# Key norm of the second attention moved to GpSimd; ternary masks of w3 and w2, their sums and the key projection placed anew

## The chip, the cores and the metric

One Trainium2 chip, all 8 of its cores. Every core runs the same program on its own sequence: 128 tokens of width 256, with its own 128 context tokens; the weights are the same for all. The time is the device time of the slowest core in microseconds (us). TensorE is called PE below, VectorE DVE, ScalarE ACT, GpSimd POOL, and SyncE, which only issues transfers here, SP.

## What is computed

Four blocks in a row, each added to its input with a tanh gate. The second and the start of the third are what the change touches:

```python
def ternary_quant(w):
    s = jnp.mean(jnp.abs(w))
    return jnp.clip(jnp.round(w / s), -1.0, 1.0) * s

# block 2: FFN with ternary weights, x is (128, 256), hidden 682
h1 = einsum('bsd,hd->bsh', layernorm(x), ternary_quant(w1))
h3 = einsum('bsd,hd->bsh', layernorm(x), ternary_quant(w3))
x = x + tanh(g_ffn[0]) * einsum('bsh,dh->bsd', silu(h1) * h3, ternary_quant(w2))

# block 3: attention over the context, 32 heads of 8
q = rmsnorm(layernorm(x) @ Wq.T, per head)      # t * rsqrt(mean(t * t) + 1e-6)
k = rmsnorm(context @ Wk.T, per head)
v = context @ Wv.T
x = x + tanh(g_xattn[1]) * softmax(q k' / sqrt(8)) v
```

Block 1 (a long convolution in the form of a linear attention) stands ahead of them, block 4 (16 experts of width 176, top 4, and a shared one) behind.

## The kernel before, in words

The program is written by hand, engine by engine: each engine has one list of instructions that it runs in order, and semaphores tie the lists together. Nothing is reordered by a scheduler, so a wait holds up everything that stands behind it on its engine. Weights are loaded once into SBUF by transfers that SP issues at the start, in the order in which they are used; none of these is touched by the change.

**Ternary weights.** round(w/s) clipped to -1, 0, 1 is made without a division for w1 and w3: a *positive mask* (`tern`, 1 where w is above s/2; `above`, L609) and a *negative mask* (`lower`, -1 where w is below -s/2; `below`, L613), each for half of a weight at a time. PE multiplies by both masks and adds the products in PSUM, so no instruction merges them. The layer norm's output is split into a high and a low part in fp32r (`xh1`, `xl1`), so each half of w1 or w3 costs four pairs of matmuls (`up_part`, L890): high and low part by positive and negative mask, each pair being 384 and 298 columns. Before that, ACT takes absolute values with row sums (`magnitudes`, L420), and PE adds these up over all partitions by two small matmuls of ones (`weight_sums`, L846); DVE makes the thresholds from them (`thresholds`, L603 and L604). For w2 it goes otherwise: ACT scales by 1/s and adds a constant that rounds (L440), DVE clamps (`clamp2`, L624), ACT takes the constant away (L450). Each of the three runs twice, once for each half of 768 columns.

**FFN from the up product on.** ACT takes silu of h1 (L435), DVE multiplies it with h3 into `g` in two parts (L673), PE transposes six blocks of `g` (L915), ACT copies them as the high part `gh_f` (L444), DVE takes the rest as the low part `gl_f` (L679), and PE runs the down product, 12 matmuls of 256 columns (L924), each with one block of the high or low part and one block of the ternary w2. DVE scales the result and adds it to x1, which gives `x2` (L694), and centers it (`xc`, L567).

**Key side of the attention.** PE projects the keys between the transposes of `g` and the down product (`context_projection(0)`, L883). ACT squares them (`ksq`, L453) and copies them (`kraw`, L454), then loads the table of the exponential. DVE sums the squares of each head (`nss`, L687), and works out the inverse root by a guess from the bits and a polynomial (L688, L656 to L666), of which six instructions stand ahead of `x2` on DVE and four behind it, and multiplies `kraw` by it (L708, `kn_ready`). ACT writes the high part of the keys (`kst`, L462), POOL the low part (L392), PE transposes both (L947), and ACT copies them out (`kT`, L474).

**Query side.** PE transposes `xc` (L929), ACT and DVE copy one half each (`xr`, L457 and L700), PE projects (L935), ACT squares (`qsq`, L459), DVE sums and takes the inverse root in the same way (L710, L711, L656 to L666) and writes the parts of the queries (`qst`, `qn`, L721 and L725). The layer norm's variance comes from `bn_stats` on DVE (L698, L559, L564), and goes into the query norm as `qeps` (L705).

`keep_warm` (L823) issues matmuls of ones whose result nobody reads, in places where PE would wait. POOL raises to the power -0.5 for the three layer norm roots that have one column each (`rsqrt`, L369).

## Time and profile before

| | us |
|---|---|
| median of 3 runs | 84.76 (84.70 to 84.78) |
| the profiled execution | 84.79 |
| its span on the slowest core, first to last instruction | 83.0 |
| spans of the 8 cores | 82.2 to 83.0 |
| PE busy, DVE busy, ACT busy, POOL busy | 73.8, 40.9, 40.8, 8.1 |

So 1.8 us of the profiled execution lie outside its span. The granted clock of TensorE is 1.000 on core 7, the slowest, and at least 0.997 on the others: it stays at the 2.4 GHz level. Times below are those of core 7, counted from its first instruction. The FFN begins at about 16 us, `x2` is made at 28 us, the attention ends at about 45 us, and the experts take the rest.

### The profile page before, as it was taken

What the parts mean: (1) busy time and instruction counts of PE and PEld (TensorE: products, weight loads), DVE (VectorE), ACT (ScalarE), POOL (GpSimd) and SP (SyncE); (2) the same over time, 40 slices, a digit from 0 to 9 for tenths busy, and PEclk for the clock granted to TensorE, in tenths of its full rate; (3) what the DMA queues carried; (4) which work ended last, traced back from release to release, by engine and by line L of the source; (5) the groups of instructions that cost most, each with busy time, mean ns of one, the idle gap of its engine ahead of it and who ended that gap; (6) DMA issues with size and microseconds to landing.
All of it is one profiled execution on the core that took longest, in us unless ns stands there. A gap on an engine that the chain in (4) does not pass through costs nothing.

```text
span 83.0 us, 1479 instructions; the slowest of 8 cores (82.2 to 83.0 us)
## 1 busy us (share of the span) xinstructions
PE 73.8 (89%) x545; PEld 58.3 (70%) x545; DVE 40.9 (49%) x130; ACT 40.8 (49%) x89; POOL 8.1 (10%) x25
## 2 busy tenths in 40 slices
PE   4997969999887696789999999999999999999950
PEld 4986638999667584665579866676777777679830
DVE  0435966999293887995019556423143222233020
ACT  6366059584689616549873224524335243626200
POOL 6075025040000003000000200000000000000000
...
GB/s 31 179 172 303 270 251 293 361 337 295 353 336 369 323 331 341 326 336 331 340 319 285 35 0 0 0 0 0 0 8 0 0 0 0 0 0 0 0 0 63
DMA packets 3462, 13.67 MB, mean 165 GB/s; under 512 B 384, under 2 KB 1024, under 8 KB 2688
## 3 DMA queue, kind: packets, MB, share of 16 engines
...
q8 instruction: 4, 0.07, 0.3%
...
HBM read 13.45 MB, written 0.13 MB: 164 GB/s over the span
## 4 chain that ended last, share of the span: by engine, by line
PE 76%; DVE 12%; ACT 5%; issue 3%; DVEq 0%; ACTq 0%
PE ps L1016 24%; PE ps L823 13%; PE ps L1042 13%; PE ps L890 5%; PE ps L831 3%; PE ps L1032 3%; PE ps L837 3%; PE ps L978 3%; PE ps L969 2%; ACT tern L450 2%; DVE queries L737 2%; DVE tapped L572 1%; PE ps L846 1%; PE ps L935 1%; ACT gh_f L444 1%
## 5 line engine op out<-in xcount | busy, mean ns | idle before, releaser
L1016 PE MATMUL ps<-wpair,xr 128*128 128x352 f32 x64 | 20.2, 461 | 0.0
L1016 PEld LDWEIGHTS ps<-wpair,xr 128*128 128x128 f32 x64 | 11.6, 190 | 5.3
L823 PE MATMUL ps<-ones 128*128 128x128 f32 x88 | 13.8, 310 | 1.7 <-DVE ones L575 1.1
L823 PEld LDWEIGHTS ps<-ones 128*128 128x128 f32 x88 | 12.4, 220 | 2.1 <-DVE ones L575 1.1
L1042 PE MATMUL ps<-wpair,gt 128*128 128x256 f32 x44 | 10.8, 379 | 0.0
L1042 PEld LDWEIGHTS ps<-wpair,gt 128*128 128x128 f32 x44 | 8.2, 190 | 2.0
L773 DVE TENSOR_TENSOR pr<-ps,s 128x352 f32<-128x352 f32 x8 | 4.2, 524 | 10.5 <-PE ps L1016 10.5
L512 ACT ACTIVATE sg<-pr,rs3sq 128x352 f32<-128x352 f32 x8 | 4.7, 589 | 8.1 <-DVE pr L773 8.1
L783 DVE TENSOR_TENSOR gg<-sg,prob 128x352 f32<-128x352 f32 x8 | 4.2, 525 | 7.1 <-ACT sg L512 6.9
L572 DVE TENSOR_TENSOR tapped<-ps,toe 128x512 f32<-128x512 f32 (+6 forms) x11 | 5.7, 584 | 3.1 <-PE ps L831 3.1
L522 ACT COPY gt<-ps 128x384 f32<-128x384 f32 (+1 forms) x8 | 3.6, 451 | 5.9 <-PE ps L1032 5.9
L506 ACT COPY s<-ps 128x352 f32<-128x352 f32 x8 | 3.6, 453 | 3.6 <-PE ps L1016 3.6
L488 ACT ACTIVATE pexp<-ps 128x512 f32<-128x512 f32 x8 | 4.5, 598 | 1.3 <-PE ps L969 1.0
L420 ACT ACTIVATE tern<-wf 128x682 fp32r<-128x682 f32 (+1 forms) x6 | 4.7, 786 | 0.0
L831 PEld LDWEIGHTS ps<-xc,keys 32*128 32x128 f32 x64 | 3.0, 220 | 1.6 <-DVE tapped L572 1.1
L831 PE MATMUL ps<-xc,keys 32*128 32x256 f32 (+7 forms) x64 | 3.5, 359 | 0.7 <-ACT skip L416 0.7
L369 POOL TENSOR_TENSOR rstd<-var,nhalf 128x1 f32<-128x1 f32 x3 | 2.1, 691 | 17.2 <-DVE var L564 13.5
L1032 PE MATMUL ps<-pk,gg 128*128 128x128 f32 x22 | 3.7, 273 | 0.0
L1032 PEld LDWEIGHTS ps<-pk,gg 128*128 128x128 f32 x22 | 2.9, 141 | 0.9 <-issue 0.2
L978 PE MATMUL ps<-pexp,vz 128*32 128x128 f32 x64 | 3.2, 283 | 0.1
L969 PE MATMUL ps<-queries,kT 64*128 64x256 f32 x16 | 2.8, 368 | 0.4 <-DVE queries L737 0.4
L742 DVE RECIPROCAL rden<-ps 128x36 f32<-128x36 f32 x1 | 0.4, 382 | 4.9 <-PE ps L991 4.9
(163 smaller groups left out, 107.9 us busy)
## 6 DMA issues: line engine op xcount, KB each, us to landing
wpair<-in_pairs SPq DMA_DIRECT2D x6, 1088.0 KB, 24.5
...
```

Source lines behind the costliest of these rows:

```text
L420: nc.scalar.activation(tern[w][:, half_of(w, h)], wraw_f[w][:, half_of(w, h)], ACT.Abs, accum_out=asum[:, w, h:h + 1]).then_inc(abs_done, 1)
L488: nc.scalar.activation(pexp[p % PBUF], score_banks(p), ACT.Exp, scale=float(AD) ** -0.5).then_inc(exp_done, 1)
L512: nc.scalar.activation(sg[c % 2], pr[c % 2], ACT.Silu, scale=rs3sq).then_inc(sg_done, 1)
L572: nc.vector.tensor_tensor(tapped[:, g0:g1, OFF[b]:OFF[b] + SPAN[b]], ps[:, bank + g0:bank + g1, at:at + SPAN[b]], toe[:, g0:g1, 0:SPAN[b]] ...
L773: nc.vector.tensor_tensor(pr[c % 2], hbank(c, 1)[:, 0:C2], s1[c % 2], ALU.mult).then_inc(pr_done, 1)
L823: nc.tensor.matmul(ps[:, bank, 0:cols].rearrange("p (r n) -> p r n", n=P), ones, ones.unsqueeze(1).broadcast_to([P, cols // P, P]), start= ...
L831: last = nc.tensor.matmul(ps[:, PART_BANK[part] + i, at:at + SPAN[b]], keys[rows, b].rearrange("p a s -> p (a s)"), xc[0][rows, SB * b:D], ...
L969: last = nc.tensor.matmul(score_banks(p)[:, r], kT[tile, p, :], queries[tile, p], start=True, stop=True, tile_position=(2 * 32 * r, 0), sk ...
L978: last = nc.tensor.matmul(pv_at[32 * c:32 * (c + 1), p // VS, :], vz[:, 4 * p + c, :], pexp[p % PBUF][:, c // 2, c % 2, :], start=p == 0, ...
L1016: last = nc.tensor.matmul(hbank(c, w)[:, 0:HE if c == SHARED else C2], a, b, start=n == 0, stop=n == len(terms[w]) - 1)
L1032: last = nc.tensor.transpose(gbank(c)[:, j * P:(j + 1) * P], src[:, at:at + P], ident)
L1042: last = nc.tensor.matmul(moe_acc, a, b, start=c == 0 and n == 0, stop=c == STEPS - 1 and n == len(terms) - 1, skip_group_check=True)
```

## The change

- **w3, second half:** a new helper `both` makes the negative mask first, waits for it, and then one `scalar_tensor_tensor` makes (w > s/2) + negative mask, that is the finished ternary weight. PE multiplies by this one instead of two masks: 2 pairs of matmuls instead of 4.
- **w2, first half:** two masks in the manner of w1, made by `above(2, 0)` ahead of `g` and by `below(2, 0)` behind it; ACT's scaling and rounding and DVE's clamp of this half are gone. PE's down product takes 3 blocks by 2 masks by 2 parts, and 3 blocks by 1 by 2 for the second half: 18 matmuls instead of 12.
- **Sums:** PE adds up w3's magnitudes ahead of the up product of w1 instead of in the middle of it, and w2's between w1 and w3 instead of in the middle of w3.
- **Key projection:** its two matmuls stand one ahead of each group of three transposes of `g`, instead of both behind them.
- **Down product:** ordered by part and mask, each piece with a wait of its own.
- **Key norm:** POOL does it: three additions for the sum of 8 squares, a scale, a power of -0.5 on 32 columns, and the multiplication of the keys.
- **Variance of x2:** ACT takes it as a sum of squares of `xc` with an accumulator; `bn_stats`, `bn_aggr` and the polynomial for the keys leave DVE.
- **`fscale`** is made ahead of `g`; `keep_warm` runs 4 instead of 5 behind the down product, and 1 instead of 2 ahead of the query projection.

DVE from the third mask of w3 to `x2`, before (`tern_161` and `lower_152` are w3's masks, `wf_159` is w2):

```order
L609 TENSOR_SCALAR tern_161<-wf_158,half_mean 128x682
L613 TENSOR_SCALAR lower_152<-wf_158,neg_half 128x682
L648 TENSOR_SCALAR fs_a<-rstd_82,half_mean,tgate 128x1
L618 RECIPROCAL inv_97<-ps 128x1
L619 TENSOR_SCALAR half_mean<-ps 128x1
L673 TENSOR_TENSOR g<-ps,sil 128x384
L673 TENSOR_TENSOR g<-ps,sil 128x298
L624 TENSOR_SCALAR wf_159<-wf_159 128x768 x2
L679 TENSOR_TENSOR gl_f<-ps,gh_f 128x384 x2
L684 TENSOR_SCALAR fscale<-fs_a,half_mean 128x1
L687 TENSOR_REDUCE nss_109<-ksq 128x32
L688 TENSOR_SCALAR nrv_111<-nss_109 128x32
```

The same stretch of DVE after the change (`tern_162` and `lower_152` are w3's, `tern_163` and `lower_153` w2's):

```order
L627 TENSOR_SCALAR lower_152<-wf_159,neg_half 128x682 x2
L634 SCALAR_TENSOR_TENSOR tern_162<-wf_159,half_mean,lower_152 128x682
L664 TENSOR_SCALAR fs_a<-rstd_82,half_mean,tgate 128x1
L666 RECIPROCAL inv_97<-ps 128x1
L617 TENSOR_SCALAR neg_half<-ps 128x1
L618 TENSOR_SCALAR half_mean<-ps 128x1
L669 TENSOR_SCALAR fscale<-fs_a,half_mean 128x1
L623 TENSOR_SCALAR tern_163<-wf_160,half_mean 128x768
L694 TENSOR_TENSOR g<-ps,sil 128x384
L694 TENSOR_TENSOR g<-ps,sil 128x298
L627 TENSOR_SCALAR lower_153<-wf_160,neg_half 128x768
L640 TENSOR_SCALAR wf_160<-wf_160 128x768
```

One mask of w3 became a `scalar_tensor_tensor` that comes after both negative masks; `fscale` and the first mask of w2 moved in front of `g`, one clamp became a mask, and behind the low parts (`gl_f`, then `x_62`) the key norm is gone.

POOL from its last pads (`gg_s`, `vz`, `g`) over the root of the FFN's layer norm (`rstd_82`) to that of the last one (`rstd_84`), before:

```order
L383 MEMSET gg_s 128x80
L386 MEMSET vz 128x3x4 x2
L386 MEMSET vz 128x2x4
L389 MEMSET g 128x86
L369 TENSOR_TENSOR rstd_82<-var_78,nhalf 128x1
L392 TENSOR_TENSOR kst<-kraw,kst 128x32x8
L369 TENSOR_TENSOR rstd_84<-var_80,nhalf 128x1
```

and the same stretch of POOL after, from that root on:

```order
L371 TENSOR_TENSOR rstd_82<-var_78,nhalf 128x1
L396 TENSOR_TENSOR ksq<-ksq 128x32x4
L398 TENSOR_TENSOR ksq<-ksq 128x32x2
L400 TENSOR_TENSOR nss_109<-ksq 128x32
L402 TENSOR_SCALAR nrv_111<-nss_109 128x32
L404 TENSOR_TENSOR nry_113<-nrv_111,nhalf 128x32
L406 TENSOR_TENSOR kraw<-kraw,nry_113 128x256
L408 TENSOR_TENSOR kst<-kraw,kst 128x32x8
L371 TENSOR_TENSOR rstd_84<-var_80,nhalf 128x1
```

Six instructions of the key norm stand ahead of the low part of the keys (`kst`) on POOL.

PE behind the up product, before, to the third matmul of the down product:

```order
L890 MATMUL ps<-lower_152,xl_88 128x298
L915 MATMUL ps<-pk,g 128x128 x6
L883 MATMUL ps<-ctxp 128x256 x2
L924 MATMUL ps<-tern_162,gh_f 128x256
L924 MATMUL ps<-tern_162,gl_f 128x256
L924 MATMUL ps<-tern_162,gh_f 128x256
```

and after, to the keep-warm ahead of the transposes of `xc`:

```order
L895 MATMUL ps<-tern_162,xl_88 128x298
L926 MATMUL ps<-ctxp 128x256
L931 MATMUL ps<-pk,g 128x128 x3
L926 MATMUL ps<-ctxp 128x256
L931 MATMUL ps<-pk,g 128x128 x3
L935 MATMUL ps<-tern_163,gh_f 128x256 x3
L935 MATMUL ps<-lower_153,gh_f 128x256 x3
L935 MATMUL ps<-tern_163,gl_f 128x256 x3
L935 MATMUL ps<-lower_153,gl_f 128x256 x3
L935 MATMUL ps<-tern_163,gh_f 128x256 x3
L935 MATMUL ps<-tern_163,gl_f 128x256 x3
L826 MATMUL ps<-ones 128x128 x4
```

The key projection's two matmuls (`ctxp`) are split around the transposes of `g`, and the down product reads w2's first half as `tern_163` and `lower_153`, its second as `tern_163` alone.

The diff, cut to its core:

```diff
@@ gpsimd, behind rsqrt(1, 2)
+            pool.wait_ge(k_taken, 1)
+            kr = kraw.rearrange("p (h d) -> p h d", d=AD)
+            kq = ksq.rearrange("p (h d) -> p h d", d=AD)
+            nc.gpsimd.tensor_tensor(kq[:, :, 0:4], kq[:, :, 0:4], kq[:, :, 4:8], ALU.add).then_inc(kss_done, 1)
+            pool.wait_ge(kss_done, 1)
+            nc.gpsimd.tensor_tensor(kq[:, :, 0:2], kq[:, :, 0:2], kq[:, :, 2:4], ALU.add).then_inc(kss_done, 1)
+            pool.wait_ge(kss_done, 2)
+            nc.gpsimd.tensor_tensor(nss[0], kq[:, :, 0], kq[:, :, 1], ALU.add).then_inc(kss_done, 1)
+            pool.wait_ge(kss_done, 3)
+            nc.gpsimd.tensor_scalar(nrv[0], nss[0], 1.0 / AD, RMS_EPS, ALU.mult, ALU.add).then_inc(kss_done, 1)
+            pool.wait_ge(kss_done, 4)
+            nc.gpsimd.tensor_tensor(nry[0], nrv[0], nhalf.broadcast_to([P, AH]), ALU.pow).then_inc(kss_done, 1)
+            pool.wait_ge(kss_done, 5)
+            nc.gpsimd.tensor_tensor(kr, kr, nry[0].unsqueeze(2).broadcast_to([P, AH, AD]), ALU.mult).then_inc(kn_ready, 1)
             pool.wait_ge(khi_done, 1)
@@ scalar
-            for h in range(2):
-                c = half_of(2, h)
-                nc.scalar.activation(wraw_f[2][:, c], wraw_f[2][:, c], ACT.Identity, bias=round_up, scale=inv2).then_inc(units_ready, 1)
+            c = half_of(2, 1)
+            nc.scalar.activation(wraw_f[2][:, c], wraw_f[2][:, c], ACT.Identity, bias=round_up, scale=inv2).then_inc(units_ready, 1)
...
-            for h in range(2):
-                c = half_of(2, h)
-                act.wait_ge(clamped, h + 1)
-                nc.scalar.activation(tern[2][:, c], wraw_f[2][:, c], ACT.Identity, bias=round_down).then_inc(tern2_ready, 1)
-            act.wait_ge(kproj_done, 1)
+            act.wait_ge(clamped, 1)
+            nc.scalar.activation(tern[2][:, c], wraw_f[2][:, c], ACT.Identity, bias=round_down).then_inc(tern2_ready, 1)
+            act.wait_ge(kproj_done, 2)
...
+            act.wait_ge(xc_ready, 3)
+            nc.scalar.activation(xsq, xc[2], ACT.Square, accum_out=ssq).then_inc(ssq_done, 1)
             act.wait_ge(q_done, 1)
@@ vector
+            def both(w, h):
+                c = half_of(w, h)
+                below(w, h)
+                dve.wait_ge(below_done, 2 * w + h + 1)
+                nc.vector.scalar_tensor_tensor(tern[w][:, c], wraw_f[w][:, c], half_mean[:, w:w + 1], lower[w][:, c].bitcast(F32),
+                                               ALU.is_gt, ALU.add).then_inc(above_done, 1)
...
-            for h in range(2):
-                above(1, h)
-                below(1, h)
+            above(1, 0)
+            below(1, 0)
+            both(1, 1)
             nc.vector.tensor_scalar(fs_a, rstd[1], half_mean[:, 1:2], tgate[:, 2:3], ALU.mult, ALU.mult).then_inc(fs_ready, 1)
-            inverse2()
+            dve.wait_ge(asum_done, 3)
+            nc.vector.reciprocal(inv2, ps[:, SUM_BANK, 2:3])
+            thresholds(2)
+            dve.wait_ge(fs_ready, 1)
+            nc.vector.tensor_scalar(fscale, fs_a, half_mean[:, 2:3], 4.0, ALU.mult, ALU.mult).then_inc(fs_ready, 1)
+            above(2, 0)
...
-            clamp2(0)
-            clamp2(1)
+            below(2, 0)
+            clamp2()
...
+            dve.wait_ge(ssq_done, 2)
+            link(nc.vector.tensor_scalar(var[2], ssq, 1.0 / D, LN_EPS * D * D, ALU.mult, ALU.add))
             nc.vector.tensor_scalar(qeps, var[2], RMS_EPS, None, ALU.mult)
@@ tensor
+            weight_sums(1)
             pe.wait_ge(xh1_done, 1)
...
+            weight_sums(2)
+            pe.wait_ge(above_done, 3)
...
+            pe.wait_ge(above_done, 4)
+            up_part(1, 1, xh1, t3)
+            up_part(1, 1, xl1, t3, final=True)
...
+            pe.wait_ge(s_wkv, 16)
             for i in range(2):
+                nc.tensor.matmul(ps[:, KV_BANK, 0:D], ctoken[:, i, :], wkv[:, i, 0:D], start=i == 0,
+                                 stop=i == KD - 1).then_inc(kproj_done, 1)
                 pe.wait_ge(g_ready, i + 1)
...
+            pe.wait_ge(gh_done, 1)
+            pe.wait_ge(above_done, 5)
+            down_part(0, gh_f, t2, first=True)
+            pe.wait_ge(below_done, 5)
+            down_part(0, gh_f, n2)
+            pe.wait_ge(gl_done, 1)
+            down_part(0, gl_f, t2)
+            down_part(0, gl_f, n2)
+            pe.wait_ge(gh_done, 2)
+            pe.wait_ge(tern2_ready, 1)
+            down_part(1, gh_f, t2)
+            pe.wait_ge(gl_done, 2)
+            down_part(1, gl_f, t2, final=True).then_inc(down_done, 1)
+            keep_warm(3, 4)
```

## Rows read from the trace of the kernel before

**Rows 1.** The page's head: span of the slowest core, and the range of all eight.

```profile
span 83.0 us, 1479 instructions; the slowest of 8 cores (82.2 to 83.0 us)
```

**Rows 2.** Chain that ended last, in order of time: start us, us, what.

```profile
22.43 0.57 DVE g L673
23.70 0.86 ACT gh_f L444 x2
24.56 1.66 ACT tern L450 x2
26.49 0.27 ACT kraw L454
...
28.20 0.50 DVE x L694 x2
31.97 0.65 DVE nrv L711
```

**Rows 3.** Timeline of PE, 20 to 27 us: start, length, instruction, idle before it.

```profile
20.97 0.56 PE L890 MATMUL ps<-tern,xh 128*128 128x384 f32 x2
21.37 0.48 PE L890 MATMUL ps<-tern,xl 128*128 128x384 f32 x2
22.00 0.48 PE L890 MATMUL ps<-lower,xl 128*128 128x384 f32 x2
23.14 0.85 PE L915 MATMUL ps<-pk,g 128*128 128x128 f32 x6 [0.66 <-DVE g L673]
23.82 1.03 PE L883 MATMUL ps<-ctxp 128*128 128x256 f32 x4
...
26.96 0.28 PE L924 MATMUL ps<-tern,gl_f 128*128 128x256 f32 x1
```

**Rows 4.** Timeline of DVE, 17 to 28 us.

```profile
17.93 0.21 DVE L643 TENSOR_SCALAR rs<-rstd,half_mean 128x1 f32<-128x1 f32 x1
18.20 0.16 DVE L603 TENSOR_SCALAR neg_half<-ps 128x1 f32<-128x1 f32 x1
19.92 0.57 DVE L613 TENSOR_SCALAR lower<-wf,neg_half 128x682 fp32r<-128x682 f32 x1
20.40 0.27 DVE L648 TENSOR_SCALAR fs_a<-rstd,half_mean,tgate 128x1 f32<-128x1 f32 x1
...
27.23 0.18 DVE L688 TENSOR_SCALAR nrv<-nss 128x32 f32<-128x32 f32 x1
```

**Rows 5.** Groups of DVE by form, 0 to 50 us: busy us, mean ns.

```profile
L752 DVE SCALAR_TENSOR_TENSOR x<-att,tgate,x 128x256 f32<-128x256 f32 x1 | 0.5, 483 | 0.0
L572 DVE TENSOR_TENSOR tapped<-ps,toe 128x768 f32<-128x768 f32 x1 | 0.9, 946 | 0.0
```

**Rows 6.** Timeline of ACT, 24 to 35 us.

```profile
24.44 0.95 ACT L450 ACTIVATE tern<-wf,round_down 128x768 fp32r<-128x768 f32 x1
26.77 1.28 ACT L455 ACT_TABLE_LOAD   x1
29.61 0.27 ACT L457 COPY xr<-ps 128x128 f32<-128x128 f32 x1 [1.35 <-PE ps L929]
31.38 0.70 ACT L462 CAST kst<-kraw 128x256 fp32r<-128x256 f32 x2
33.40 0.59 ACT L474 CAST kT<-ps 128x512 fp32r<-128x512 f32 x1 [0.88 <-PE ps L947]
34.63 0.69 ACT L481 CAST qst<-qst 128x128 fp32r<-128x128 f32 x2 [0.65 <-DVE qst L721]
```

**Rows 7.** POOL: the power of line 369 (min/median/max ns), and its timeline.

```profile
L369 POOL TENSOR_TENSOR rstd<-var,nhalf x3: 548/595/929, 4.2 to 46.0; 128x1 f32<-128x1 f32 x3
11.91 0.73 POOL L380 TENSOR_TENSOR skip<-skip,ctxm 128x256 f32<-128x256 f32 x1 [4.49 <-ACT skip L416]
12.72 0.73 POOL L382 TENSOR_TENSOR x0p<-skip,x 128x256 f32<-128x256 f32 x1
31.85 0.72 POOL L392 TENSOR_TENSOR kst<-kraw,kst 128x256 fp32r<-128x256 f32 x1 [13.96 <-ACT kst L462]
```

More of the change, by code:

```diff
@@ L207, in build @@
         n1, n3 = [i.rearrange("p (k c) -> p k c", k=KD) for i in lower]
+        lower.append(place("lower2", HB // 2 * D, F32R))
+        n2 = lower[2].rearrange("p (j d) -> p j d", j=HB // 2)
         plan["at"] = later
@@ L681, in _ @@
                                         gh_f[:, half * i:half * (i + 1), :].bitcast(F32), ALU.subtract).then_inc(gl_done, 1)
-            dve.wait_ge(fs_ready, 1)
-            dve.wait_ge(half_ready, 3)
-            nc.vector.tensor_scalar(fscale, fs_a, half_mean[:, 2:3], 4.0, ALU.mult, ALU.mult).then_inc(fs_ready, 1)
-            dve.wait_ge(k_taken, 1)
-            link(nc.vector.tensor_reduce(nss[0], ksq.rearrange("p (h d) -> p h d", d=AD), AX.X, ALU.add))
-            nc.vector.tensor_scalar(nrv[0], nss[0], 1.0 / AD, RMS_EPS, ALU.mult, ALU.add).then_inc(kss_done, 1)
-            dve.wait_ge(kss_done, 1)
-            link(guess(0))
-            square_guess(0)
+            dve.wait_ge(fs_ready, 2)
             dve.wait_ge(down_done, 1)
-            dve.wait_ge(fs_ready, 2)
             link(nc.vector.scalar_tensor_tensor(x2, ffn_acc, fscale, x1, ALU.mult, ALU.add, accum_out=xsum[1]))
             center(2, x2)
-            mark(horner(0, 3))
-            nc.vector.bn_stats(stats[2], x2).then_inc(stats_done, 1)
             dve.wait_ge(xcT_done, 2)
             nc.vector.tensor_copy(xr2[:, 1, :], ps[:, LN2_BANKS[1], 0:P]).then_inc(xr2_dve, 1)
-            aggregate(2)
-            settle()
-            link(horner(0, 2))
-            link(horner(0, 1), variance(2))
+            dve.wait_ge(ssq_done, 2)
+            link(nc.vector.tensor_scalar(var[2], ssq, 1.0 / D, LN_EPS * D * D, ALU.mult, ALU.add))
             nc.vector.tensor_scalar(qeps, var[2], RMS_EPS, None, ALU.mult)
-            link(horner(0, 0))
-            kr = kraw.rearrange("p (h d) -> p h d", d=AD)
-            nc.vector.tensor_tensor(kr, kr, head_scale(0), ALU.mult).then_inc(kn_ready, 1)
             dve.wait_ge(qsq_done, 1)
@@ L892, in up_part @@
                         last.then_inc(up_done, 1)
[L894 to L908 removed]
+            pe.wait_ge(above_done, 1)
+            up_part(0, 0, xh1, t1, first=True)
+            pe.wait_ge(below_done, 1)
+            up_part(0, 0, xh1, n1)
+            pe.wait_ge(xl1_done, 1)
+            up_part(0, 0, xl1, t1)
+            up_part(0, 0, xl1, n1)
+            pe.wait_ge(above_done, 2)
+            up_part(0, 1, xh1, t1)
+            up_part(0, 1, xl1, t1)
+            pe.wait_ge(below_done, 2)
+            up_part(0, 1, xh1, n1)
+            up_part(0, 1, xl1, n1, final=True)
+            weight_sums(2)
+            pe.wait_ge(above_done, 3)
+            up_part(1, 0, xh1, t3, first=True)
+            up_part(1, 0, xl1, t3)
+            pe.wait_ge(below_done, 3)
+            up_part(1, 0, xh1, n3)
+            up_part(1, 0, xl1, n3)
+            pe.wait_ge(above_done, 4)
+            up_part(1, 1, xh1, t3)
+            up_part(1, 1, xl1, t3, final=True)
             half = HB // 2
             pe.wait_ge(half_ready, 3)
+            pe.wait_ge(s_wkv, 16)
             for i in range(2):
+                nc.tensor.matmul(ps[:, KV_BANK, 0:D], ctoken[:, i, :], wkv[:, i, 0:D], start=i == 0,
+                                 stop=i == KD - 1).then_inc(kproj_done, 1)
                 pe.wait_ge(g_ready, i + 1)
@@ L916, in _, with down_part @@
                 last.then_inc(gT_done, 1)
-            pe.wait_ge(s_wkv, 16)
-            context_projection(0).then_inc(kproj_done, 1)
-            for b in range(HB):
-                if b % half == 0:
-                    pe.wait_ge(tern2_ready, b // half + 1)
-                    pe.wait_ge(gl_done, b // half + 1)
-                for n, part in enumerate((gh_f, gl_f)):
-                    last = nc.tensor.matmul(ffn_acc, part[:, b, :], t2[:, b, :], start=b == 0 and n == 0, stop=b == HB - 1 and n == 1)
-            last.then_inc(down_done, 1)
-            keep_warm(3, 5)
+            def down_part(i, part, masks, first=False, final=False):
+                for b in range(half * i, half * (i + 1)):
+                    last = nc.tensor.matmul(ffn_acc, part[:, b, :], masks[:, b % half if masks is n2 else b, :], start=first and b == 0,
+                                            stop=final and b == HB - 1)
+                return last
+            pe.wait_ge(gh_done, 1)
[12 more added lines that the diff above has]
+            keep_warm(3, 4)
             pe.wait_ge(xc_ready, 3)
@@ L931, in _ @@
             pe.wait_ge(s_small, 16)
-            keep_warm(3, 2)
+            keep_warm(3, 1)
             for k in range(KD):
```

33 lines of the change are left out of this document (7 added, 26 removed).

## Prediction

> **What bounds the kernel now.** Start with the span: 83.0 us on the slowest core, in an execution that took 84.79 us [rows 1], so 1.79 us lie around it; the median of the three runs is 84.76. Then read the chain that ended last in order of time, because the share of busy time says nothing about which wait counts. Between 22 and 32 us it goes [rows 2]: the product `g` on DVE (22.43), the high part `gh_f` on ACT (23.70), the last rounding of w2 on ACT (24.56), the copy of the keys `kraw` on ACT (26.49), the key norm's instructions on DVE, and only then `x2` (28.20). The reader is to see two things. First, the down product is not what `x2` waits for: its last matmul starts at 26.96 and is 0.28 long [rows 3], so it is over at 27.24, and `x2` comes 0.96 later, because the first six instructions of the key norm stand ahead of it on DVE. Second, the down product itself waits for ACT, which takes w2's two halves one after the other. From `x2` on, the query side is a chain of single steps that moves as a block: whatever `x2` gains, the end gains, unless the keys or ACT come late.
>
> **The up product.** w3's second half takes 2 pairs of matmuls instead of 4. A pair in the stream costs 22.00 - 21.37 over two, 0.31 us; a pair behind the small sums costs 21.37 - 20.97 = 0.40 [rows 3]. The sums are moved, not removed, and one break in the stream goes, because w3's sums now stand in front of the first pair. PE therefore ends 2 x 0.31 + 0.09 = 0.71 earlier: its last pair starts at 21.29, and as `g` followed that pair by 0.43 (22.43 - 22.00), PE would let it start at 21.72.
>
> DVE is later than that. Before, the four masks of w3 end at 20.49, at a pitch of 0.49 (17.93 to 20.40 holds them and the thresholds) [rows 4]. The third now ends at 20.00. The thresholds followed the instruction in front by 0.27 (18.20 - 17.93); the sum they wait for now comes before the up product, so between 0 and 0.2 of this goes, and I take 0.1: 19.90. Then comes the new three-operand instruction on 682 columns. No row has it at this size. A two-input product of 768 columns takes 0.946, the same kind of instruction on 256 takes 0.483 [rows 5]; scaled down from the first it is 0.84 to 0.95, and if it ran at a mask's rate 0.57. I take 0.88, near the first: end at 20.80. Behind it stand `fs_a` (0.27 [rows 4]), the reciprocal, two thresholds and `fscale`, for which I estimate 0.6 together, then the first mask of w2, on 768 columns 0.57 x 768/682 = 0.64. `g` starts at about 21.87. So DVE, not PE, sets it, **0.56 earlier** than before; a wrong three-operand cost moves this one for one between PE's 21.72 and 21.94.
>
> **Transposes and key projection.** Six transposes took 23.82 - 23.14 = 0.68, and the projection 1.03 [rows 3]. Its first matmul (0.51) now hides in PE's wait for `g`, and costs nothing while `g` comes 0.5 after the up product, as here. Its second stands in front of the second group of transposes and is paid: `g`'s first part ends at 22.43, three transposes run from 22.57 to 22.91, the matmul to 23.42, three transposes to 23.76, 0.06 before their old end. Nearly all that `g` gained is given away here. ACT's two high parts took 0.86 from 23.70 [rows 2]; now they end at about 24.5.
>
> **Rounding of w2 and down product.** ACT rounds one half instead of two; each costs 0.95, 0.83 at their pitch (24.56 to 26.21 is two) [rows 2, 6]. It ends at 25.3 instead of 26.21, **0.91 earlier**. Before that, PE has done 12 of its now 18 matmuls: the masks of w2's first half are ready at 21.9 and 23.4, the parts of `g` at 23.6 and 24.3, and 12 times 0.11 end at 25.2 (the old 12 go from 25.4 to 26.96 and their pitch is 0.11 to 0.15). So the six additional ones lie in PE's old wait. Six are left: 25.35 + 5 x 0.113 + 0.28 = 26.20.
>
> **x2.** With no key norm in front it follows at 26.26 instead of 28.20: **1.94 us earlier**. Of that, 0.9 come from the key norm leaving DVE (28.20 to 27.30, where the old down product would allow it) and 1.04 from the ternary part. What is late next:
> ACT's table load. `kraw` ends 0.91 earlier, at 25.85, and the table load (1.28) and its dummy are through at 27.35, while the copy `xr`, at 29.61 before, is due at 27.67 [rows 6]. It stays 0.3 clear. The square for the variance stands between this copy and `qsq` and fits in the 1.2 us between them. One keep-warm less there gives at most 0.1, taken as nothing, since the copies, not PE, set that point.
>
> **The key norm on POOL.** It starts when `kraw` is there, at 25.85. The low part of the keys, 256 columns with two inputs, takes 0.72, as do the two others of that size, and a dependent one follows after 0.08 (11.91 + 0.73 to 12.72) [rows 7]. Additions on 128, 64 and 32 columns, the scale on 32 and the multiplication on 256 lie between 1.44 (all time per column) and 3.6 (all of it fixed). With a fixed part of 0.15, an estimate between zero and the 0.55 that one column of the power takes, they are 0.44, 0.30, 0.22, 0.22 and 0.72, together 1.90, and six handovers 0.48. The keys are normed at 28.23 + P, with P for the power on 32 columns.
> When are they needed? ACT took the high part at 31.38 before, which is now 29.44. Behind it ACT had 34.63 - 33.99 = 0.64 to spare after the first `kT` [rows 6]. So P may be **up to 1.85 us** at no cost, and each further 1 us costs 1 us; at 3.8 all the gain is gone. P is the one large unknown. Only the power on one column is in the trace, 0.548 and 0.595, and 0.929 where DVE's masks ran beside it [rows 7]. If almost all of that is fixed, P is about 0.6; if 0.40 of it is per column, P is 0.15 + 32 x 0.40 = 12.95. I take a value between 1 and 1.8, nearer to the low end, because the columns are independent, but this is a choice, not a reading.
> The Trainium skill (GPSIMD Engine Reference, Elementwise: side-by-side cycle accounting) gives about 2.6 cycles per element for two inputs; as an estimate by it, 32 columns would add 0.07 us, and the sum would stand as made. The 0.55 us for one column says already that the power is no such operation.
>
> **Sum.** 84.79 - 1.94 = 82.85; 0.1 for POOL and DVE getting in each other's way (next part): 82.95; the median lay 0.03 under the profiled execution: **82.9 us**.
>
> **Rivals.**
> *The power is slow (ends slower).* One mechanism: POOL works the power column by column, ACT waits for the normed keys with everything of the attention queued behind that wait (`kT`, the parts of `qst`), and PE's query transposes wait for ACT. It decides from P = 3.8 us, 0.11 per column. At the full price of one column it costs 12.95 - 1.85 = 11.1 us: 94.0. For it speaks the size of the one-column price, against it that part of it must be fixed.
> *The power is in between,* 1.85 to 3.7 us: 83.0 to 84.6.
> *POOL holds DVE up.* In the rows, DVE's step for `nrv` on 32 columns takes 0.18 when alone [rows 4] and 0.65 when POOL's low part runs beside it, from 31.97 until just after POOL's end at 32.57 [rows 2, 7]. That stall of 0.46 is on the chain today and moves along with it. New is that the centering of `x2`, now at 26.79, meets POOL's second and third additions. It can cost from nothing to the longest of the additions, 0.44, which gives 83.3; I have put in 0.1. The dependence is on where POOL's instructions fall, so the 0.46 may also vanish (82.4), should the keys' low part come later.
> The Trainium skill (SBUF — State Buffer, Who interferes with whom) says that VectorE in a two-port mode and GpSimd shut each other out for a whole instruction. The 0.65 against 0.18 agrees with it. Taken to its end it speaks against the change, since a long power would then hold back small steps of DVE too.
> *Only half of it comes.* If ACT's or DVE's part of the ternary work gains nothing, the down product ends at 27.24 as before and `x2` follows it: 84.79 - 0.90 = 83.9. Against it stands that one whole rounding leaves ACT's chain; I count it into the in-between case. No change at all would need P at 3.6 to 4.0.
>
> **Chances.** Forecast 0.48 (82.4 to 83.2), POOL holding DVE up 0.11 (83.2 to 83.6), the in-between cases 0.13 (83.0 to 84.6), no change 0.04, the slow power 0.24 (85.0 to 94.0). About 0.2% is what a measurement of this kernel can tell from no change. So faster 0.72, same 0.04, slower 0.24. The range must take in a first piece of the slow case, 0.04 up to 85.8, to hold 0.8, and reaches down to 82.3 for the vanished stall.
>
> **What would show it.** `g` near 21.9, the last rounding of w2 ending near 25.3, `x2` near 26.3 with no key norm before it on DVE; the power's row on POOL (under 1.85 us or not); the high part of the keys starting right behind `qsq`, which means that the keys were in time, or idle time on ACT ahead of it, released by POOL. The three-operand instruction should read 0.84 to 0.95 us, the centering of `x2` 0.35 unless POOL holds it. The forecast is wrong if the power is above 1.85 us, or if the second projection matmul or ACT puts `x2` behind 26.6.

## The result, and the profile of the changed kernel

| | before | after |
|---|---|---|
| median, us | 84.70 (84.61 to 84.79, 10 runs) | 88.37 (88.02 to 89.47, 9 runs) |
| the profiled execution | 84.79 | 88.62 |
| its span | 83.0 | 86.8 |

The change makes the kernel slower, 1.0426 times as long (95% interval 1.0411 to 1.0442), 3.67 us. The forecast was 82.9. Single runs in which the cores of one half of the chip ran clearly longer, or which lay over 1.5% above the fastest of their kernel, are left out of all ratios, but not of the medians and ranges: one of after (89.47), one of e1 (87.55), two of e5 (89.53 and 89.54), and one each of the kernel before beside e5 to e8 (85.98) and beside e9 and e10 (85.96).

The head of the page (span, busy time, and of its 40 slices POOL and PE's granted clock), for [rows 1]:

```profile
span 86.8 us, 1470 instructions; the slowest of 8 cores (85.3 to 86.8 us)
PE 75.6 (87%) x543; PEld 60.2 (69%) x543; DVE 39.4 (45%) x119; ACT 39.4 (45%) x89; POOL 15.6 (18%) x31
...
PEclk9999999999999998555999999999999999999999
```

POOL is busy for 15.6 us instead of 8.1, and three slices of the clock line read 5: for about 6.5 us TensorE's clock is at the 1.2 GHz level. Before, it stayed at 2.4 GHz.

The chain that ended last, in order of time (start, us, what), around the place of [rows 2]:

```profile
24.64 0.84 ACT tern L463
...
26.08 0.47 POOL ksq L396
...
27.70 5.45 POOL nry L404
...
34.18 0.41 ACT kst L476
...
35.17 1.94 PE ps L973 x8
37.11 1.71 PE ps L826 x8
```

`x2` has left the chain. It now goes from the last rounding of w2 into POOL, stays there for 7.8 us, 5.45 of them in the one power, and comes back through ACT to PE, which then works off three blocks of 8 matmuls at 1.7 to 1.9 us each: the transposes of the keys (L973), keep-warm (L826), and, from 38.82, the transposes of the queries (L980). PE needs the low part of the keys too, which POOL writes behind ACT's first half of the high part: it runs from 34.35 to 35.07 and is the last to end before PE starts at 35.17, although the profile names ACT. The waits of the same stretch (engine and line, waited for: us in total, times, longest) name the same two steps:

```profile
PE ps L973 <- ACT kst L476: 4.8, 1, 4.8
ACT kst L476 <- POOL kraw L406: 3.9, 1, 3.9
```

The timelines (start, length, instruction, idle before it) show both halves of the prediction. PE, which answers to [rows 3]:

```profile
21.64 0.48 PE L895 MATMUL ps<-tern,xl 128*128 128x384 f32 x2
...
29.35 1.03 PE L886 MATMUL ps<-ctxp 128*128 128x256 f32 x4
35.17 1.94 PE L973 MATMUL ps<-pk,kst 128*128 128x128 f32 x8 [4.79 <-ACT kst L476]
...
40.46 0.91 PE L995 MATMUL ps<-queries,kT 64*128 64x256 f32 x6
```

DVE, for [rows 4]:

```profile
14.70 0.48 DVE L647 SCALAR_TENSOR_TENSOR x<-ps,tgate,x0p 128x256 f32<-128x256 f32 x1 [0.31 <-PE ps L840]
...
20.20 0.93 DVE L634 SCALAR_TENSOR_TENSOR tern<-wf,half_mean,lower 128x682 fp32r<-128x682 f32 x1
...
22.21 0.92 DVE L694 TENSOR_TENSOR g<-ps,sil 128x384 f32<-128x384 f32 x2
...
26.66 0.48 DVE L705 SCALAR_TENSOR_TENSOR x<-ps,fscale,x 128x256 f32<-128x256 f32 x1 [1.43 <-PE ps L935]
...
27.18 0.35 DVE L581 TENSOR_SCALAR xc<-x,xsum 128x256 f32<-128x256 f32 x1
...
30.70 0.18 DVE L677 TENSOR_SCALAR nry<-nrv 128x32 int32<-128x32 int32 x1
...
31.23 0.18 DVE L683 TENSOR_TENSOR nrv<-nrt,nrv 128x32 f32<-128x32 f32 x1
...
33.48 0.51 DVE L728 TENSOR_TENSOR qst<-qn,qst 128x128 fp32r<-128x128 f32 x1
```

ACT, for [rows 6]:

```profile
24.53 0.94 ACT L463 ACTIVATE tern<-wf,round_down 128x768 fp32r<-128x768 f32 x1
...
26.02 1.28 ACT L467 ACT_TABLE_LOAD   x1
...
28.07 0.27 ACT L469 COPY xr<-ps 128x128 f32<-128x128 f32 x1 [0.55 <-PE ps L955]
...
33.87 0.71 ACT L476 CAST kst<-kraw 128x256 fp32r<-128x256 f32 x2 [3.93 <-POOL kraw L406]
```

POOL, for [rows 7]:

```profile
26.08 0.46 POOL L396 TENSOR_TENSOR ksq<-ksq 128x128 f32<-128x128 f32 x1 [7.88 <-ACT kraw L466]
26.62 0.30 POOL L398 TENSOR_TENSOR ksq<-ksq 128x64 f32<-128x64 f32 x1
27.00 0.25 POOL L400 TENSOR_TENSOR nss<-ksq 128x32 f32<-128x32 f32 x1
27.33 0.28 POOL L402 TENSOR_SCALAR nrv<-nss 128x32 f32<-128x32 f32 x1
27.70 5.43 POOL L404 TENSOR_TENSOR nry<-nrv,nhalf 128x32 f32<-128x32 f32 x1
33.21 0.63 POOL L406 TENSOR_TENSOR kraw<-kraw,nry 128x256 f32<-128x256 f32 x1
```

**How to compare them.** The step that makes x1, the FFN's input, starts at 14.70 here and at 14.38 before, and it moves with each execution (14.25 to 15.41 in the profiles below), the same code notwithstanding. So the reader takes distances: from x1 to `x2`, where the ternary part and DVE's key norm lie, and from `x2` to the first product of queries and keys (L995, before L969), where the keys are waited for. The two rows of the kernel before that [rows 2] don't hold are, from its timelines of DVE and PE:

```profile
14.38 0.48 DVE L631 SCALAR_TENSOR_TENSOR x<-ps,tgate,x0p 128x256 f32<-128x256 f32 x1 [0.31 <-PE ps L837]
...
36.42 0.50 PE L969 MATMUL ps<-queries,kT 64*128 64x256 f32 x4
```

Before: 28.20 - 14.38 = 13.82 and 36.42 - 28.20 = 8.22. After: 26.66 - 14.70 = 11.96 and 40.46 - 26.66 = 13.80. The change **gains 1.86 us ahead of `x2` and loses 5.58 us behind it**; the sum, 3.72, is the measured 3.67 to within 0.05. From that product to the end the spans leave 46.3 us after and 46.6 before, so nothing is lost there.

PE's clock, in the stretch (columns: stretch, its length, busy us of PE, PEld, DVE, ACT, POOL with instructions, granted clock, DMA share, GB/s):

```profile
32.00:34.00 2.00, 0.00 (x0) 0.00 (x0) 1.88 (x8) 0.13 (x1) 1.76 (x2) 1.00 0.94 311
34.00:36.00 2.00, 0.83 (x4) 0.86 (x5) 0.00 (x0) 0.97 (x5) 0.72 (x1) 0.57 0.98 343
36.00:38.00 2.00, 2.00 (x12) 2.00 (x11) 0.00 (x0) 1.47 (x4) 0.00 (x0) 0.50 1.03 357
...
42.00:44.00 2.00, 2.00 (x38) 1.03 (x30) 0.03 (x1) 1.89 (x5) 0.00 (x0) 1.00 0.92 324
```

PE does nothing between 30.4 and 35.2. The clock is at 1.00 up to 34.25 and at 0.50 from 34.5 on, so it falls while PE still waits, 0.7 to 0.9 us before its next work; it stays there until 41 and is back at 1.00 from 41.25. The eight transposes of the keys, 1.06 us in the kernel before (at 32.68), take 1.94.

### The profile page after: what moved, and what is told of

It is laid out like the page before. It is cut to its first block, busy times and chain, and to the rows that moved or that the text cites. A ratio compares the mean times of both kernels' runs of the same rounds, so it can differ in the third digit from the quotient of the medians.

```text
span 86.8 us, 1470 instructions; the slowest of 8 cores (85.3 to 86.8 us)
## 1 busy us (share of the span) xinstructions
PE 75.6 (87%) x543; PEld 60.2 (69%) x543; DVE 39.4 (45%) x119; ACT 39.4 (45%) x89; POOL 15.6 (18%) x31
## 3 DMA queue, kind: packets, MB, share of 16 engines
HBM read 13.45 MB, written 0.13 MB: 156 GB/s over the span
## 4 chain that ended last, share of the span: by engine, by line
PE 73%; POOL 9%; ACT 5%; DVE 4%; DMA 3%; issue 3%; DVEq 0%; POOLq 0%; ACTq 0%
PE ps L1042 23%; PE ps L1068 12%; PE ps L826 9%; POOL nry L404 6%; PE ps L895 5%; DMA x<-in_x 3%; PE ps L834 3%; PE ps L1058 3%; PE ps L840 3%; PE ps L1004 3%; PE ps L995 2%; PE ps L973 2%; PE ps L980 2%; DVE tapped L586 1%; ACT pexp L502 1%
## 5 line engine op out<-in xcount | busy, mean ns | idle before, releaser
L826 PE MATMUL ps<-ones 128*128 128x128 f32 x84 | 14.2, 325 | 1.6 <-DVE ones L589 1.0
L826 PEld LDWEIGHTS ps<-ones 128*128 128x128 f32 x84 | 12.9, 235 | 2.0 <-DVE ones L589 1.0
L973 PE MATMUL ps<-pk,kst 128*128 128x128 f32 x8 | 1.9, 424 | 4.8 <-ACT kst L476 4.8
L404 POOL TENSOR_TENSOR nry<-nrv,nhalf 128x32 f32<-128x32 f32 x1 | 5.4, 5434 | 0.1
L973 PEld LDWEIGHTS ps<-pk,kst 128*128 128x128 f32 x8 | 1.6, 224 | 5.2 <-ACT kst L476 5.2
L740 DVE TENSOR_TENSOR queries<-ps,pk 128x256 fp32r<-128x256 f32 x8 | 2.7, 412 | 5.3 <-PE ps L980 5.3
```

The source lines that it names most:

```text
L404: nc.gpsimd.tensor_tensor(nry[0], nrv[0], nhalf.broadcast_to([P, AH]), ALU.pow).then_inc(kss_done, 1)
L826: nc.tensor.matmul(ps[:, bank, 0:cols].rearrange("p (r n) -> p r n", n=P), ones, ones.unsqueeze(1).broadcast_to([P, cols // P, P]), start= ...
L973: last = nc.tensor.transpose(ps[:, r, j * P:(j + 1) * P], flat[:, b * P:(b + 1) * P], ident)
```

## The experiments

The ratio of each is to the kernel before, in runs on the same chip (medians 85.07 for e1 to e4, 84.82 for e5 to e8, 84.69 for e9 and e10). The last two columns are the distances explained above, from the profiled execution.

The distances are those of the slowest core. Where it isn't typical the text says so: e4's 8.39 is 8.15 to 8.22 on its seven other cores, and the 13.80 of after is 13.45 to 13.81 over all of its cores.

| run | median, us (range) | ratio (95%) | x1 to `x2` | `x2` to queries by keys |
|---|---|---|---|---|
| before | 84.70 | 1 | 13.82 | 8.22 |
| after | 88.37 (88.02 to 89.47) | 1.0426 (1.0411 to 1.0442) | 11.96 | 13.80 |
| e1, power on 8 columns | 83.92 (83.36 to 87.55) | 0.9818 (0.9756 to 0.9881) | 11.95 | 8.27 |
| e2, PE kept busy | 86.63 (86.15 to 87.06) | 1.0156 (1.0099 to 1.0214) | 11.97 | 11.30 |
| e3, ternary part alone | 84.04 (83.77 to 84.62) | 0.9877 (0.9814 to 0.9940) | 12.76 | 8.20 |
| e4, power on DVE | 83.07 (82.97 to 84.00) | 0.9759 (0.9709 to 0.9808) | 11.95 | 8.39 |
| e5, key norm on POOL alone | 89.41 (89.22 to 89.54) | 1.0510 (1.0440 to 1.0580) | 12.90 | 13.81 |
| e6, e4 with w3 in two masks | 83.85 (83.36 to 84.37) | 0.9873 (0.9823 to 0.9923) | 12.46 | 8.34 |
| e7, e4 with the key projection behind | 82.89 (82.79 to 83.98) | 0.9784 (0.9732 to 0.9835) | 12.15 | 8.22 |
| e8, e4 with w2 rounded | 83.58 (83.45 to 83.84) | 0.9847 (0.9807 to 0.9888) | 12.66 | 8.16 |
| e9, key norm on DVE, spread | 82.61 (82.46 to 82.79) | 0.9757 (0.9731 to 0.9783) | 12.15 | 7.75 |
| e10, e7 again beside e9 | 83.02 (82.95 to 83.24) | 0.9808 (0.9781 to 0.9835) | 12.09 | 8.16 |

Because the chips differ a little, a time that an expectation names is best compared with the ratio times 84.70: 83.2, 86.0, 83.7, 82.7 and 89.0 for e1 to e5, all inside the ranges expected, and 83.6, 82.9 and 83.4 for e6 to e8, of which the last is 0.1 below its range.

**e1: the power on 8 of its 32 columns** (the scales of the other 24 are set to 1 beforehand). The theory is that the power's price is per column and that this one instruction is the whole loss; the rival is that POOL's key norm as such, its handovers and its share of SBUF, is too slow.

```diff
-            nc.gpsimd.tensor_tensor(nry[0], nrv[0], nhalf.broadcast_to([P, AH]), ALU.pow).then_inc(kss_done, 1)
+            nc.gpsimd.tensor_tensor(nry[0][:, 0:8], nrv[0][:, 0:8], nhalf.broadcast_to([P, 8]), ALU.pow).then_inc(kss_done, 1)
```

> The changed kernel with POOL's power on 8 of the 32 columns; the other 24 scales of the keys are left at 1, so the output is not the reference's. Theory A (the power's length is the whole trouble): it read 5.43 us for 32 columns and 0.55 for one, 0.157 per column, so 8 should take about 1.65 us; that is inside the 1.85 us that the prediction allowed, the high part of the keys follows qsq at once, PE stays at its upper clock and the time is 82.9 (82.5 to 83.3). Theory B (the moved masks and the split key projection cost as much as they give): the time stays at 84.5 or more. Theory C (POOL beside DVE costs): between them, with DVE steps of 0.6 us instead of 0.2 behind qsq.

From its timeline of all engines:

```profile
28.40 1.65 POOL L405 TENSOR_TENSOR nry<-nrv,nhalf 128x8 f32<-128x8 f32 x1
...
30.80 0.71 ACT L477 CAST kst<-kraw 128x256 fp32r<-128x256 f32 x2 [0.15 <-POOL kraw L407]
...
31.28 0.72 POOL L409 TENSOR_TENSOR kst<-kraw,kst 128x256 fp32r<-128x256 f32 x1 [0.52 <-ACT kst L477]
...
31.41 0.63 DVE L678 TENSOR_SCALAR nry<-nrv 128x32 int32<-128x32 int32 x1
...
32.10 1.06 PE L974 MATMUL ps<-pk,kst 128*128 128x128 f32 x8 [1.02 <-ACT kst L477]
```

The power took 1.65. With 0.55 for one column [rows 7] and 5.43 for 32, the price is 0.157 us per column from 1 to 8 ((1.65 - 0.55) / 7) and again from 8 to 32 ((5.43 - 1.65) / 24), with 0.39 that is fixed. On all eight cores it reads 1.65 or 1.66, and 5.43 or 5.44 in after, e2 and e5. ACT waits for POOL by 0.15 only, the distance behind `x2` is 8.27, 0.05 more than before, and the whole loss is gone: 0.9818 of 84.70 is 83.2, and with it goes the rival. Ahead of the queries' transposes PE still waits 0.40 for DVE, so the keys weren't even the last to come.

**e2: PE kept busy while it waits.** Is the loss only the power's length, or does the drop of the clock cost something of its own?

```diff
             context_projection(1).then_inc(vproj_done, 1)
+            keep_warm(3, 20)
```

> The changed kernel with 20 keep-warm matmuls on PE behind the value projection, in the 4.8 us in which it now waits for the keys. Nothing else is touched, so the power still takes 5.43 us. Theory A1 (part of the loss is PE's clock, which fell to half in that wait and stayed there for the transposes of keys and queries and the keep-warm between them, 1.9, 1.7 and 1.7 us in the trace): the granted clock stays at 1.0, the transposes of the keys take about 1.0 us, and the time falls by 2 to 2.8 us, to 85.6 to 86.4. Theory A2 (the clock doesn't matter, ACT and DVE set the pace there): it stays within 0.3 us of 88.4.

Its PE timeline, and its clock:

```profile
30.17 4.63 PE L826 MATMUL ps<-ones 128*128 128x128 f32 x40
35.14 1.06 PE L974 MATMUL ps<-pk,kst 128*128 128x128 f32 x8 [0.34 <-issue]
...
36.93 1.05 PE L981 MATMUL ps<-pk,qst 128*128 128x128 f32 x8
37.91 0.64 PE L996 MATMUL ps<-queries,kT 64*128 64x256 f32 x4
```

```profile
34.00:38.00 4.00, 3.67 (x34) 3.38 (x32) 0.65 (x2) 2.40 (x9) 0.72 (x1) 1.00 1.01 319
```

The keys come no earlier, 35.14 against 35.17. But now the clock is at 1.00 throughout, the three blocks take 1.05 to 1.06 each, and from the keys' first transpose to the product it is 2.77 instead of 5.29. The kernel is faster than after by 0.0270 of 84.70, **2.3 us**, thanks to 40 matmuls that compute nothing (2.50 by the distances). The interval of e2's ratio is 0.5 us to each side, but its cores agree: 11.29 to 11.32 behind `x2`, against 13.45 to 13.81 on those of after. So the lower clock is 2.2 to 2.5 us of the loss by core, 2.50 on the slowest, and with the clock kept up the change would have lost 1.3 (0.0156 x 84.70).

**e3: the ternary part alone,** the key norm put back on DVE where it was.

```diff
@@ gpsimd
-            nc.gpsimd.tensor_tensor(kq[:, :, 0:4], kq[:, :, 0:4], kq[:, :, 4:8], ALU.add).then_inc(kss_done, 1)
...
@@ vector, ahead of x2
+            link(nc.vector.tensor_reduce(nss[0], ksq.rearrange("p (h d) -> p h d", d=AD), AX.X, ALU.add))
+            nc.vector.tensor_scalar(nrv[0], nss[0], 1.0 / AD, RMS_EPS, ALU.mult, ALU.add).then_inc(kss_done, 1)
+            dve.wait_ge(kss_done, 1)
+            link(guess(0))
+            square_guess(0)
```

> The changed kernel with the key norm back on DVE as it was before, six instructions ahead of x2 and the rest behind it; masks, sums, key projection, down product and the variance on ACT stay as changed. Theory A: kraw comes 0.9 us earlier, so the six instructions end 0.9 to 1.1 us earlier and x2 with them, at about 27.2 instead of 28.2; time 83.7 (83.4 to 84.0). Theory B (the ternary part gains nothing): 84.5 or more. The difference to e1 is what the key norm costs where it stands on DVE, about 0.8 us.

x1 to `x2` is 12.76, 1.06 shorter than before, where 0.9 to 1.1 was expected; the time follows (0.9877, 1.04 us).

**e5: the other half alone,** POOL's key norm in the kernel before, with nothing of the ternary part: the lines on POOL as in the diff of the change, and on DVE the keys' sum of squares, guess, polynomial and multiplication gone.

> The kernel before with one part of the change alone: the key norm on POOL, power included. The ternary part, the sums, the key projection and the variance are as before. Theory A: x2 comes at 27.3, as the old down product allows, but the keys need 7.8 us on POOL from kraw (26.8) and are normed at about 34.6, 1.1 us later than in the changed kernel, and PE's clock falls in the wait as it did there; time 89.4 (88.9 to 89.9). That is 4.6 us over before, and it shows that the key norm alone carries the whole loss. Theory B (part of the loss is in the ternary part): 88.0 or less.

`x2` comes 13.82 - 12.90 = 0.92 earlier and the distance behind it is 13.81, as in after (13.80). The two halves are separable: 1.06 (e3) and 0.92 (e5) would be 1.98 ahead of `x2`, of which 1.86 come together. The clock falls here too (0.50 in the windows 36 to 40 us), so it isn't the ternary part that brings it.

**e4: the gain without the power.** POOL keeps the sums of squares and the two 256-column steps, DVE works out the inverse root by the polynomial, in its idle time behind the centering.

```diff
@@ gpsimd
-            pool.wait_ge(kss_done, 4)
-            nc.gpsimd.tensor_tensor(nry[0], nrv[0], nhalf.broadcast_to([P, AH]), ALU.pow).then_inc(kss_done, 1)
@@ vector
             center(2, x2)
+            dve.wait_ge(kss_done, 4)
+            link(guess(0))
+            square_guess(0)
             dve.wait_ge(xcT_done, 2)
             nc.vector.tensor_copy(xr2[:, 1, :], ps[:, LN2_BANKS[1], 0:P]).then_inc(xr2_dve, 1)
+            for n in (3, 2, 1):
+                link(horner(0, n))
+            horner(0, 0).then_inc(kss_done, 1)
```

> The changed kernel, with POOL adding up the squares and multiplying the keys, and DVE taking the inverse root by its guess and polynomial, behind the centering of x2, in the pauses of the query chain; the whole computation. Nine small DVE steps of 0.2 us need about 1.9 us between 27.5 and 29.9, where the changed kernel leaves DVE idle for 1.8 us. Theory A: x2 stays at 26.3 to 26.6, the keys are normed about 0.7 us after the last step and just in time, the clock stays up, and the time is 83.0 (82.6 to 83.5), under both kernels. If the steps delay the query chain instead, 83.5 to 84.0.

All of the gain ahead of `x2` stays (11.95), and behind it the distance is near that of before (8.39). One DVE step is still held beside POOL's low part of the keys. Here it is L675, by 0.76 - 0.18 = 0.58. Before, it was L711, which took 0.65 [rows 2]; the same instruction, L718 below, takes 0.24, so it was held by 0.41:

```profile
30.48 0.24 DVE L718 TENSOR_SCALAR nrv<-nss,qeps 128x32 f32<-128x32 f32 x1
...
30.75 0.73 POOL L406 TENSOR_TENSOR kst<-kraw,kst 128x256 fp32r<-128x256 f32 x1 [0.51 <-ACT kst L474]
...
30.76 0.76 DVE L675 TENSOR_SCALAR nry<-nrv 128x32 int32<-128x32 int32 x1
```

L675 on 32 columns takes 0.18 elsewhere (30.70 in the DVE rows of after); here it ends just after POOL's instruction. On the seven other cores it also starts within 0.01 us of POOL's instruction, but takes 0.18, and the two-input step behind it (L679) is held instead, 0.60 in place of 0.19, while POOL's takes 0.77.

**e6: how much the three-operand mask of w3 is worth** (e4, with w3's second half as two masks again).

```diff
-            both(1, 1)
+            above(1, 1)
+            below(1, 1)
...
@@ tensor
+            pe.wait_ge(below_done, 4)
+            up_part(1, 1, xh1, n3)
+            up_part(1, 1, xl1, n3, final=True)
```

> The kernel of e4 with w3's second half as two masks again, four pairs of matmuls in place of two. DVE is done 0.4 us sooner with the masks but PE needs 0.63 us more, so g should start at about 22.7 instead of 22.26 and the end move by 0.4 to 0.5: 83.5. If the three-operand instruction gives away what PE saves, it stays within 0.15 us of e4.

x1 to `x2` grows by 0.51, the time by 0.97 in ratios, 0.0114 of 84.70, and by 0.46 in the two distances together (0.58 on the middle core); the intervals hold all of these. So the instruction does not give away what PE saves.

**e8: the two masks of w2** (e4, with the first half rounded by ACT again).

```diff
-            above(2, 0)
...
-            below(2, 0)
-            clamp2()
+            clamp2(0)
+            clamp2(1)
```

> The kernel of e4 with both halves of w2 rounded by ACT and clamped by DVE, as before, 12 matmuls in the down product. ACT's chain is 0.83 us longer: the last rounding ends at about 26.3 instead of 25.5 and kraw 0.9 us later, so x2 comes 0.5 to 0.8 later and the keys 0.9 later: 83.8 (83.5 to 84.1). This is the price of the rounding that the two masks take away.

x1 to `x2` grows by 0.71, and 0.23 of it come back behind `x2` (8.16 against 8.39), so 0.48 are left; but this is e4's slowest core, on the middle core it is 0.67, and in ratios 0.0088, 0.75. PE waits for ACT's rounding again, 1.49 us:

```profile
24.27 1.76 ACT L464 ACTIVATE tern<-wf,round_down 128x768 fp32r<-128x768 f32 x2
...
25.35 0.60 PE L941 MATMUL ps<-tern,gh_f 128*128 128x256 f32 x3 [1.49 <-ACT tern L464]
```

**e7: the key projection behind the transposes** (e4, undoing its split).

```diff
...
             for i in range(2):
-                nc.tensor.matmul(ps[:, KV_BANK, 0:D], ctoken[:, i, :], wkv[:, i, 0:D], start=i == 0,
-                                 stop=i == KD - 1).then_inc(kproj_done, 1)
                 pe.wait_ge(g_ready, i + 1)
...
+            context_projection(0).then_inc(kproj_done, 1)
```

> The kernel of e4 with both matmuls of the key projection behind the six transposes, as before. The prediction said that the split gives away about 0.4 us between g and the second high part. Theory A: the high part comes 0.4 us sooner, but the projection (1.0 us) now stands in front of the down product's 18 matmuls on PE, which become the limit, and x2 comes 0.1 to 0.2 us later: 83.2. Theory B (PE has the time): x2 comes 0.4 us earlier, 82.7.

`x2` comes 0.20 later, and the distance behind it is 0.17 shorter; 20.37 against e4's 20.34 in sum. On the middle core it is 20.35 against 20.15, and the ratios differ by 0.0025, 0.21 us, in the same direction but inside their intervals. So the split gives at most some 0.2 us here, and that isn't shown; it costs nothing. With the projection behind, PE runs without a break to its last matmul of the down product, with it between, ACT is the one that sets the end.

**e9: a version without POOL in the norm.** If POOL's 256-column steps hold DVE up, the norm belongs on DVE entirely, with four short instructions ahead of `x2` (they fit into its wait for the down product), the rest in the gaps behind the centering; DVE writes the keys' high part itself, so that POOL's low part falls ahead of the query's root and not into it. **e10** is e7 again, on the same chip.

```diff
@@ vector, ahead of x2 (against e7)
+            link(nc.vector.tensor_reduce(nss[0], ksq.rearrange("p (h d) -> p h d", d=AD), AX.X, ALU.add))
+            nc.vector.tensor_scalar(nrv[0], nss[0], 1.0 / AD, RMS_EPS, ALU.mult, ALU.add).then_inc(kss_done, 1)
+            dve.wait_ge(kss_done, 1)
+            link(guess(0))
+            mark(nc.vector.tensor_tensor(nrt[0], nry[0], nry[0], ALU.mult))
...
@@ behind the centering
+            kr = kraw.rearrange("p (h d) -> p h d", d=AD)
+            nc.vector.tensor_tensor(kst[:, :, 0, :].bitcast(F32R), kr, head_scale(0), ALU.mult).then_inc(kss_done, 1)
+            dve.wait_ge(kss_done, 2)
+            nc.vector.tensor_tensor(kr, kr, head_scale(0), ALU.mult).then_inc(kn_ready, 1)
```

> The kernel of e7 with the key norm on DVE alone: sum of squares, guess and its square in DVE's 1.1 us of idle time ahead of x2, the rest behind the centering, the high part of the keys written by DVE as well, so that POOL's low part (0.72 us) can run at about 29.7 to 30.4 beside DVE's sum of squares for the queries. Theory A: in e4 and e7 POOL's low part held one small DVE step of the query root for 0.76 and 0.58 us instead of 0.18; moved in front of it, the stall goes and the time falls by 0.3 to 0.5 below e10. Theory B (the stall is not POOL's doing, or it moves to the next step): within 0.1 us of e10.

> The kernel of e7 again, as the control of e9 on the same chip: 82.9 (82.7 to 83.1).

Timelines of all engines, of e9 and of e10:

```profile
26.40 0.48 DVE L698 SCALAR_TENSOR_TENSOR x<-ps,fscale,x 128x256 f32<-128x256 f32 x1
...
29.63 0.72 POOL L395 TENSOR_TENSOR kst<-kraw,kst 128x256 fp32r<-128x256 f32 x1 [11.87 <-DVE kraw L711]
...
30.44 0.18 DVE L664 TENSOR_SCALAR nry<-nrv 128x32 int32<-128x32 int32 x1
```

```profile
30.61 0.76 POOL L406 TENSOR_TENSOR kst<-kraw,kst 128x256 fp32r<-128x256 f32 x1 [0.52 <-ACT kst L474]
...
30.81 0.58 DVE L675 TENSOR_SCALAR nry<-nrv 128x32 int32<-128x32 int32 x1
```

In e10 the first step of the query's root takes 0.58 beside POOL, in e9 it takes 0.18, with POOL's step over at 30.35. e9 changes more than the place of POOL's step, so the steps around have to be compared: from `x2` to the start of this one it is 4.04 us in both runs, to the start of the next 4.26 in e9 and 4.66 in e10, and the 0.40 is still there at the first product (7.75 against 8.16). It is the measured difference too: 82.61 against 83.02, 0.41. e9 is the lowest median of all, 2.1 us under before; against e4, whose ratio is the same 0.976 with a wider interval, it can't be called faster, against its own control it can.

## Why the prediction was wrong

**The failed step is the power's price:** "I take a value between 1 and 1.8, nearer to the low end, because the columns are independent, but this is a choice, not a reading." It measured 5.43. Both ends of the bracket were far off, at 0.6 and 12.95; the nearest row gave one column at 0.55, of which 0.157 are per column, the rest fixed. The rival *the power is slow* had the mechanism right, ACT waiting for the normed keys with the rest queued behind, and its 85.0 to 94.0 holds the time; the price lies beyond its point of decision, 3.8 us or 0.11 per column, which no run tests. It was given 0.24, and its 94.0 was scaled from 0.40 per column. That its range holds 88.37 is in part luck, because the clock, below, was no part of it.

**The second miss is "each further 1 us costs 1 us".** By that rule 5.43 would have cost 5.43 - 1.85 = 3.58 and the kernel would have come out at 82.95 + 3.58 = 86.5, near e2's 1.0156 x 84.70 = 86.0 and not near 88.37. The loss behind `x2`, 5.58, is made of three parts by the distances: 0.05 for POOL's norm with a power of 1.65 (e1), 11.30 - 8.27 = 3.03 for the power, and 13.80 - 11.30 = 2.50 for the clock (e2). The 3.03 is below 3.58; with it fits that in e1 PE still waits 0.40 for the queries and DVE is held 0.45 at L678, which a longer power first fills. The 2.50 was in none of the terms: behind a wait of 4.8 us PE ran at half its clock, and three blocks of eight matmuls stood on the chain, one of them a keep-warm that stands behind the wait and is itself paid at half the clock (1.7 us in the chain).
The Trainium skill (TensorE: Matmul & The Clock Gate, Part 1) says that the array's clock has two levels and that the hardware chooses by how busy PE has been of late. The windows of after agree: 1.00 up to 34.25, then 0.50, in and behind a wait that began at 30.4, and 1.00 again from 41.25, with PE at work since 35.2.

**Right, or within 0.16 us** (the after times less the 0.32 by which x1 starts later):

| step | predicted | measured |
|---|---|---|
| last pair of the up product | 21.29 | 21.32 |
| three-operand mask, length | 0.88 (0.84 to 0.95) | 0.93 |
| `g` | 21.87 | 21.89 |
| last rounding of w2 ends | 25.3 | 25.15 |
| `kraw` ends | 25.85 | 25.69 |
| `x2` | 26.26 | 26.34 |
| POOL's additions and scale | 0.44, 0.30, 0.22, 0.22 | 0.46, 0.30, 0.25, 0.28 |
| POOL's multiplication | 0.72 | 0.63 |

So the gain of 1.94 ahead of `x2` was there (1.86; e3 and e5 give its halves as 1.06 and 0.92 where 1.04 and 0.9 stood), and the table load and `xr` stayed clear of each other. A power of 1.65 us, inside the allowance of 1.85, cost nothing in e1, and 82.9 would have been about the time of a kernel with such a power: e1 gives 83.2 (82.6 to 83.7).
*Only half of it comes* did not happen, nor *the power is in between* (whose upper end, by the sum itself, is 82.9 + 3.7 - 1.85 = 84.75 and not 84.6).

**POOL holds DVE up** was half right. The centering of `x2`, beside POOL's additions, takes 0.35 and is not held, so the 0.1 in the sum had nothing to pay for there. The stall of today was read as 0.46 from two different instructions; L711 takes 0.24 alone, so it is 0.41. The power itself, 5.43 us long, didn't hold DVE's steps: eight of them run beside it from 30.70 to 32.32 at 0.18 to 0.21, with the two-input ones among them (31.23). What does hold DVE are POOL's instructions with two inputs of 256 columns: 0.51 instead of 0.28 (33.48 in after), 0.63 (e1), 0.76 (e4), 0.58 (e10) instead of 0.18. In e9 it is out of the way, and the 0.40 come back, as the prediction said of the stall that may vanish. The fear that "a long power would then hold back small steps of DVE too" was wrong. The Trainium skill (SBUF — State Buffer, Who interferes with whom) has the ports that the two share held for a whole instruction; the 256-column rows agree with it, the power's don't, and here the measurement decides.

Left open: whether DVE's steps lengthen the power. No run had it on 32 columns with DVE at rest, and on one column it takes 0.93 beside DVE's 682-column masks, where it takes 0.55 otherwise [rows 7]. What speaks against it on 32 columns is that the price per column is the same at 8, where only three DVE steps ran beside it (28.77 to 29.82 in e1), and that it reads 5.43 or 5.44 on every core of after, e2 and e5.
